# Attention's product with v as twelve 32-column float32 matmuls per pair of heads

## The edit

v is one float32 tile without ones in it, for all units, and `ones` is a tile of 32 columns. For each unit, eight matmuls multiply 32 columns of v (two heads, two halves of the 64 head columns, two halves of the keys) with exp, and write to rows 0, 32, 64 and 96 of `o_ps`. Four more multiply `ones` with exp and write the sums over 128 keys each to the four row blocks of the other half of the same bank. VectorE turns the sums straight from PSUM, adds the two halves of the keys, inverts, spreads and multiplies once over 128 rows. The steps `probs`, `den` and `v` of VectorE's list are gone, as are `probs` and `den` from ScalarE's and `probs` from GpSimd's; the other steps keep their order, and TensorE's list is as before. The rows of Wo are reordered on the host to match the order of the head columns.

```diff
-WHOLE_STEPS = [("v", 0)]
+WHOLE_STEPS = []
...
-        v = [sb(f"v_{half}", [128, JC, H // 2, 2, DH], F32 if ("v", half) in WHOLE else F32R) for half in range(2)]
-        v_rest = sb("v_rest", [128, JC, H, DH], F32R)
...
+        v = sb("v", [128, JC, H, DH])
...
+        ones = sb("ones", [128, 32])
...
+        inverse = sb("inverse", [128, T])
+        den_sum = sb("den_sum", [128, T // 32])
...
-                    for half in range(2):
-                        last = pool.memset(v[half][:, :, :, 1, :] if whole_v(half) else as_f32(v[half][:, :, :, 1, :]), 1.0)
-                    last.then_inc(ones_set, 1)
+                    pool.memset(ones[:, :], 1.0).then_inc(ones_set, 1)
...
-                elif what == "probs":
-                    pool.wait_ge(probs_hi, SCALAR_PROBS.index((b, k)) + 1)
-                    wait(pool, exp_done, b, k)
-                    pool.tensor_tensor(probs[1][:, k % 2, :, :, :], exp_s[:, k % 2, :, :, :],
-                                       as_f32(probs[0][:, k % 2, :, :, :]), ALU.subtract).then_inc(gpsimd_lo, 1)
...
-                    evac(v[half][:, j, :, 0, :], src.rearrange("p (h d) -> p h d", d=DH), v_hi)
-                elif what == "probs":
-
-                    wait(act, clipped, b, k)
-                    wait(act, pv_mm, b, k - 2)
-                    act.activation(probs[0][:, k % 2, :, :, :], s_ps[k % 2][:, :, :, :], ACT.Exp, scale=SCALE) \
-                        .then_inc(probs_hi, 1)
...
-                elif what == "den":
-
-                    wait(act, pv_mm, b, k)
-                    if b * NU + k // 2 >= 2:
-                        wait_o_lo(act, *divmod(b * NU + k // 2 - 2, NU))
-                    for h in range(2):
-                        last = act.activation(o_raw[64 * h:64 * h + 64, k % 4, :], o_ps[k % 2][64:128, h, :], ACT.Copy)
-                    last.then_inc(den_copied, 1)
...
                 elif what == "apply":
-                    half = k // 4
-                    wait_v(pe, b, 1 + 2 * half)
+                    wait(pe, v_hi, b, 1 + 2 * (k // 4))
                     wait(pe, o_normed, b, k - 2)
-                    heads = [v[half][:, :, 2 * (k % 4) + h, :, :].rearrange("p j a d -> p j (a d)") for h in range(2)]
-                    if whole_v(half):
-                        wait(pe, exp_done, b, k)
+                    if b == 0 and k == 0:
+                        pe.wait_ge(ones_set, 1)
+                    wait(pe, exp_done, b, k)
+                    for j in range(JC):
+                        for d in range(2):
+                            for h in range(2):
+                                rows = slice(64 * d + 32 * h, 64 * d + 32 * h + 32)
+                                pe.matmul(o_ps[k % 2][rows, 0, :], v[:, j, 2 * k + h, 32 * d:32 * d + 32],
+                                          exp_s[:, k % 2, h, j, :], start=j == 0, stop=False, skip_group_check=True)
+                    for j in range(JC):
                         for h in range(2):
-                            for j in range(JC):
-                                last = pe.matmul(o_ps[k % 2][:, h, :], heads[h][:, j, :], exp_s[:, k % 2, h, j, :],
-                                                 start=j == 0, stop=j == JC - 1)
-                        last.then_inc(pv_mm, 1)
-                        continue
-                    pe.wait_ge(probs_hi, SCALAR_PROBS.index((b, k)) + 1)
-                    for part in range(2):
-                        for h in range(2):
-                            for j in range(JC):
-                                pe.matmul(o_ps[k % 2][0:DH if part else 2 * DH, h, :],
-                                          v_rest[:, j, 2 * k + h, :] if part else heads[h][:, j, :],
-                                          probs[0][:, k % 2, h, j, :], start=part + h + j == 0, stop=False,
-                                          skip_group_check=True)
-                    if (b, k) in VECTOR_PROBS:
-                        pe.wait_ge(vector_lo, VECTOR_PROBS.index((b, k)) + 1)
-                    else:
-                        pe.wait_ge(gpsimd_lo, GPSIMD_PROBS.index((b, k)) + 1)
-                    for h in range(2):
-                        for j in range(JC):
-                            last = pe.matmul(o_ps[k % 2][:, h, :], heads[h][:, j, :], probs[1][:, k % 2, h, j, :],
-                                             start=False, stop=j == JC - 1, skip_group_check=True)
+                            rows = slice(64 * j + 32 * h, 64 * j + 32 * h + 32)
+                            last = pe.matmul(o_ps[k % 2][rows, 1, :], ones[:, :], exp_s[:, k % 2, h, j, :],
+                                             start=False, stop=True, skip_group_check=True)
                     last.then_inc(pv_mm, 1)
...
-                elif what == "probs":
-                    dve.wait_ge(probs_hi, SCALAR_PROBS.index((b, k)) + 1)
-                    wait(dve, exp_done, b, k)
-                    sub(probs[1][:, k % 2, :, :, :], exp_s[:, k % 2, :, :, :], probs[0][:, k % 2, :, :, :], vector_lo)
                 elif what == "norm":
 
-                    slot = k % 4
-                    wait(dve, den_copied, b, k)
-                    dve.transpose(den_T[:, :], o_raw[:, slot, :]).then_inc(den_turned, 1)
+                    wait(dve, pv_mm, b, k)
+                    dve.transpose(den_T[:, :], o_ps[k % 2][:, 1, :]).then_inc(den_turned, 1)
                     wait(dve, den_turned, b, k)
-                    dve.reciprocal(den_inv[:, :], den_T[:, 0:T:32]).then_inc(inverted, 1)
+                    for blocks in range(2):
+                        last = dve.tensor_tensor(den_sum[64 * blocks:64 * blocks + 64, :], den_T[0:64, 0:T:32],
+                                                 den_T[64:128, 0:T:32], ALU.add)
+                    last.then_inc(den_added, 1)
+                    wait(dve, den_added, b, k)
+                    dve.reciprocal(den_inv[:, :], den_sum[:, :]).then_inc(inverted, 1)
                     wait(dve, inverted, b, k)
-                    dve.transpose(o_raw[:, slot, :].rearrange("p (a b) -> p a b", b=32),
+                    dve.transpose(inverse[:, :].rearrange("p (a b) -> p a b", b=32),
                                   den_inv[:, :, None].to_broadcast([128, T // 32, 32])).then_inc(inv_spread, 1)
                     wait(dve, inv_spread, b, k)
-                    for h in range(2):
-                        rows = slice(64 * h, 64 * h + 64)
-                        last = dve.tensor_tensor(o_raw[rows, slot, :], o_ps[k % 2][0:64, h, :], o_raw[rows, slot, :],
-                                                 ALU.mult)
-                    last.then_inc(o_normed, 1)
+                    if b * NU + k // 2 >= 2:
+                        wait_o_lo(dve, *divmod(b * NU + k // 2 - 2, NU))
+                    dve.tensor_tensor(o_raw[:, k % 4, :], o_ps[k % 2][:, 0, :], inverse[:, :], ALU.mult) \
+                        .then_inc(o_normed, 1)
...
-                elif what == "v":
-                    half, j = divmod(k, 2)
-                    wait(dve, v_hi, b, k)
-                    heads = slice(8 * half, 8 * half + 8)
-                    sub(v_rest[:, j, heads, :], src.rearrange("p (h d) -> p h d", d=DH), v[half][:, j, :, 0, :], v_lo)
...
-        "Wo": chunks(a["L0_xattn_Wo"], 2),
+
+        "Wo": chunks(a["L0_xattn_Wo"].reshape(-1, 2, 2, 32, D).transpose(0, 2, 1, 3, 4).reshape(INNER, D), 2),
```

More of the change, by code:

```diff
@@ L91, in gated_cross_attention_and_lora_ffn @@
     WHOLE = WHOLE_STEPS
[L92 to L95, removed]
     VECTOR_O = [(b, u) for what, b, u in VECTOR if what == "o"]
@@ L112, in gated_cross_attention_and_lora_ffn @@
             c_in = [full.enter_context(nc.sbuf_tensor(f"c_in{b}", [128, KC * M + 2], F32)) for b in range(B)]
-            exp_s = full.enter_context(nc.sbuf_tensor("exp_s", [128, 2, 2, JC, T], F32))
         w_lo = {n: sb(n + "_lo", s, F32R) for n, s in SHAPES.items()}
         c_lo = [sb(f"cT_lo{b}", [128, KC * M + 2], F32R) for b in range(B)]
-        probs_lo_part = sb("probs_lo_part", [128, 2, 2, JC, T], F32R)
         with ExitStack() as projections:
@@ L132, in gated_cross_attention_and_lora_ffn @@
         cT = [(sb(f"cT_hi{b}", [128, KC, M], F32R), of_context(c_lo[b])) for b in range(B)]
-        probs = sb("probs_hi_part", [128, 2, 2, JC, T], F32R), probs_lo_part
+        exp_s = sb("exp_s", [128, 2, 2, JC, T])
         gate_in = sb("gate_in", [128, KC, GA])
@@ L195, in gated_cross_attention_and_lora_ffn @@
         xT_hi, x2T_hi = event("xT_hi", 1), event("x2T_hi", 1)
-        probs_hi, exp_done, den_copied = event("probs_hi", NP), event("exp_done", NP), event("den_copied", NP)
+        exp_done, den_added = event("exp_done", NP), event("den_added", NP)
         o_hi, downT_ready, inter_hi = event("o_hi", NU), event("downT_ready", 1), event("inter_hi", 4)
-        q_lo, k_lo, v_lo = event("q_lo", NG), event("k_lo", NG), event("v_lo", 4)
+        q_lo, k_lo = event("q_lo", NG), event("k_lo", NG)
```

(16 more changed lines are left out.)

## The computation

```python
q = x @ Wq                                  # x after a layernorm
k, v = split(context @ Wkv)
sim = einsum('bhid,bhjd->bhij', q, k) * SCALE
sim = clip(where(mask, sim, -max), -5.0, 5.0)
attn = softmax(sim)
out = einsum('bhij,bhjd->bhid', attn, v)    # the product that the change touches
x = x + tanh(g_xattn) * (out @ Wo + bo)
x = x + tanh(g_ffn) * lora_ffn(layernorm(x))  # 8 experts, top 1
```

## Where the time went without the edit

| | |
|---|---|
| time, median of 3 runs | 131.59 us (130.65 to 131.94) |
| the profiled execution: its time, its span on the slowest core | 131.4 us, 129.1 us |
| granted TensorE clock, all cores | 0.998 to 1.0 |
| busy: VectorE | 90.7 us (70%) |
| busy: ScalarE | 76.4 us (59%) |
| busy: GpSimd | 64.5 us (50%) |
| weight loads on TensorE (overlap its matmuls) | 113.8 us (88%) |
| chain that ended last: TensorE, VectorE, DMA, GpSimd, ScalarE | 69%, 9%, 7%, 6%, 4% |

### Profiler output for the unedited kernel

One profiled execution on the slowest core, in us unless ns is written; L12 is line 12 of the kernel. 1 busy time (PEld: TensorE's weight loads), 2 busy tenths in 40 slices (PEclk: granted clock), 3 DMA queues, 4 the chain that ended last, 5 costly groups with the idle time before them and its releaser, 6 DMA issues.

```text
span 129.1 us, 2560 instructions; the slowest of 8 cores (127.8 to 129.1 us)
## 1 busy us (share of the span) xinstructions
PE 122.6 (95%) x966; PEld 113.8 (88%) x966; DVE 90.7 (70%) x192; ACT 76.4 (59%) x124; POOL 64.5 (50%) x63
## 2 busy tenths in 40 slices
PE   5976999999999999999999999999999999999991
PEld 5974997789989989999889998999899999999991
DVE  0335885269979959789999689899998985270711
ACT  3143758836878988859866656997797101103400
POOL 4230099870730699992169306799963706000000
PEclk9999999999999999999999999999999999999999
DMA  3989998800000000000003900000000000110011
GB/s 90 208 239 345 347 331 220 252 24 0 5 3 0 3 5 0 0 0 0 5 0 94 364 11 5 0 0 0 0 5 0 0 0 8 41 41 0 0 41 41
DMA packets 3883, 8.80 MB, mean 68 GB/s; under 512 B 560, under 2 KB 1072, under 8 KB 3872
## 3 DMA queue, kind: packets, MB, share of 16 engines
q1 hardware_dynamic: 3872, 8.65, 21.8%
HBM read 8.13 MB, written 0.52 MB: 67 GB/s over the span
## 4 chain that ended last, share of the span: by engine, by line
PE 69%; DVE 9%; DMA 7%; POOL 6%; ACT 4%; issue 2%; SPq 2%; DVEq 0%; ACTq 0%
PE o_ps L590 8%; DMA wk_in<-in_Wk 7%; PE s_ps L577 6%; PE g_ps L682 6%; PE o_ps L598 4%; PE g_ps L524 4%; POOL wv_lo L373 4%; PE g_ps L537 4%; PE g_ps L532 4%; PE s_ps L658 3%; PE g_ps L686 3%; PE g_ps L658 3%; DVE s_ps L783 3%; PE g_ps L554 2%; PE o_ps L608 2%; PE g_ps L547 2%
## 5 line engine op out<-in xcount | busy, mean ns | idle before, releaser
L783 DVE SCALAR_TENSOR_TENSOR s_ps<-s_ps,bound 128x1024 f32<-128x1024 f32 x16 | 19.4, 1227 | 4.7 <-PE s_ps L577 4.6
L390 POOL TENSOR_TENSOR probs_lo_part<-exp_s,probs_hi_part 128x1024 fp32r<-128x1024 f32 x7 | 16.9, 2415 | 5.5 <-ACT exp_s L457 5.5
L457 ACT ACTIVATE exp_s<-s_ps 128x1024 f32<-128x1024 f32 x16 | 16.4, 1023 | 0.1
L590 PE MATMUL o_ps<-exp_s,v 128*128 128x256 f32 x64 | 15.3, 382 | 0.0
L465 ACT ACTIVATE o_raw<-o_ps 64x256 f32<-64x256 f32 x32 | 12.2, 381 | 5.2 <-PE o_ps L590 3.8
L802 DVE TENSOR_TENSOR o_raw<-o_ps,o_raw 64x256 f32<-64x256 f32 x32 | 13.3, 417 | 0.8
L590 PEld LDWEIGHTS o_ps<-exp_s,v 128*128 128x128 f32 x64 | 11.7, 189 | 1.7
L395 POOL TENSOR_TENSOR oT_lo<-o_raw,oT_hi 128x512 fp32r<-128x512 f32 x7 | 9.0, 1293 | 5.9 <-ACT oT_hi L415 5.9
L452 ACT ACTIVATE probs_hi_part<-s_ps 128x1024 fp32r<-128x1024 f32 x8 | 8.2, 1026 | 2.0 <-DVE s_ps L783 1.9
L373 POOL TENSOR_TENSOR wv_lo<-wv_in,wv_hi 128x1024 fp32r<-128x1024 f32 x2 | 4.8, 2418 | 7.7 <-ACT wv_hi L415 7.7
L694 DVE TENSOR_TENSOR kT_lo<-g_ps,kT_hi 128x512 fp32r<-128x512 f32 x8 | 5.5, 690 | 3.5 <-ACT kT_hi L415 3.4
(11 more groups left out here) (141 smaller groups left out, 349.7 us busy)
## 6 DMA issues: line engine op xcount, KB each, us to landing
wq_in<-in_Wq SPq DMA_DIRECT2D x4, 256.0 KB, 9.5
wk_in<-in_Wk SPq DMA_DIRECT2D x4, 256.0 KB, 9.1
wv_in<-in_Wv SPq DMA_DIRECT2D x2, 512.0 KB, 9.9
wi_in<-in_wi SPq DMA_DIRECT2D x2, 512.0 KB, 9.3
wf_in<-in_wf SPq DMA_DIRECT2D x2, 512.0 KB, 10.3
wo_in<-in_Wo SPq DMA_DIRECT2D x2, 512.0 KB, 14.1
c_in<-in_ctxT SPq DMA_DIRECT2D x2, 257.0 KB, 9.7
x_s<-in_x SPq DMA_DIRECT2D x2, 256.0 KB, 6.4
```

What stands on the lines that cost most here:

```text
L390: pool.tensor_tensor(probs[1][:, k % 2, :, :, :], exp_s[:, k % 2, :, :, :], as_f32(probs[0][:, k % 2, :, :, :]), ALU.subtract).then_inc(gp ...
L457: act.activation(exp_s[:, k % 2, :, :, :], s_ps[k % 2][:, :, :, :], ACT.Exp, scale=SCALE) \
L590: last = pe.matmul(o_ps[k % 2][:, h, :], heads[h][:, j, :], exp_s[:, k % 2, h, j, :], start=j == 0, stop=j == JC - 1)
L783: dve.scalar_tensor_tensor(s, s, -LIMIT, limit.to_broadcast([128, 2 * JC, T]), ALU.max, ALU.min).then_inc(clipped, 1)
```

## On the chip

Slower: a run takes 4.0% more time than it did.

| | before | after |
|---|---|---|
| median of 4 runs | 131.76 us (130.65 to 132.74) | 136.94 us (135.97 to 138.01) |
| ratio, with its 95% interval | | 1.0405 (1.0244 to 1.0567) |
| span of the profiled execution, slowest core | 129.1 us | 134.2 us |

The change made the kernel 4% slower. The ratio is taken from the fast runs; the slow run of each kernel, 132.74 and 137.71 us, is in the medians alone.

The account below looks back on a forecast made before the run. The prediction took TensorE to bound the kernel (busy 122.6 us). From 131.6 us it added 41.5 us for the new products and took off 25.2 us for the old, giving 147.9 us; with 1 us credited it predicted 147 us, range 129 to 151.

Parts of the forecast that it names:

- the product with v was taken to run two records deep, not four: TensorE's product with v: starts keep program order, second passes wait; 2.59 us a product, 41.5 us for sixteen.
- The term for the product: TensorE's product with v: 41.5 us for sixteen after the change, in place of 25.2 us before.
- all four blocks run at once: TensorE's product despite two passes: 1.30 us each, sixteen 20.7 us, kernel 127 us; faster by over 1% given 0.25.
- the loss that the scores show: Imperfect overlap of small operands in TensorE's scores, a factor of 1.15, which lifts 127 us to 130 us.
- The returns to full operands: TensorE leaving tiled matmuls: 0.2 us once after scores; a tiled product may pay it too, up to 3 us in all.
- the forecast's credit of 1 us: Work removed from GpSimd, ScalarE and the final multiplies: 1 us gained, for buffers that come free earlier.
- That the other engines' work is not on TensorE's path: GpSimd's subtractions, ScalarE's copies and exponentials, half the final multiplies: none on TensorE, so removing them is credited only 1 us.

## Review

### Why the prediction was wrong

The forecast was 147 us, slower, because of TensorE. The kernel did get slower, from 131.76 to 136.94 us, but for another reason, so that the direction came out as forecast is luck. **The main cause is the 32 small adds that VectorE makes over the two halves of the keys. Both their inputs are in SBUF, and an add that started while GpSimd was reading SBUF waited for the end of that instruction.** (SBUF is the on-chip memory of most tiles; those whose names end in `_ps` lie in PSUM, which TensorE writes.) On the slowest core ten of the 32 were held, and the 32 were busy 17.5 us for about 5.4 us of work. With the adds left out the kernel took 129.39 us. With most of GpSimd's subtractions, all those that ran beside the adds, and its bias additions replaced by fills, which read nothing, it took 129.37 us. With one input of each add in PSUM, computing the same, it took 130.92 us.

- **The step that failed: the product with v was taken to run two records deep, not four.** A record is one matmul instruction of the profile, and a float32 matmul has two. The forecast held that the two records on the same 32 columns make the matmuls behind them wait, so that only two of the four 32-column blocks overlap. A unit's product (one pair of heads) would then take 2.59 us, and sixteen 41.5 us. They took 1.43 us each, 22.9 us. One record at a time at 0.216 us would be 24 x 0.216 = 5.18 us, so on average 3.6 records ran at once; the starts come in fours, with 0.216 us from one four to the next. In a kernel that gives each block its four records with v in a row, the 16 of a unit took 1.02 us, against 1.00. A block's second record does not keep other blocks' records waiting. The Trainium skill, "TensorE: Matmul & The Clock Gate", The mechanism, says that matmuls start in strict program order; by that rule the forecast's pace would have held, and the measurement decides against it for float32 pairs over four column blocks.
- **The term for the product** thus has the other sign: 22.9 - 25.2 = -2.3 us where the forecast had +16.3.
- **The rival, "all four blocks run at once", 1.30 us a unit and 127 us, or 130 us with the loss that the scores show,** was right in its mechanism and near in its size: 1.43 us a unit, and 129.4 us once nothing is held.
- **What was not in the forecast at all: the adds.** The sum has no term for the new lines of the diff that add the two halves of `den_T`. That `den_T[0:64]` and `den_T[64:128]` are both SBUF, and that GpSimd, busy 64.5 us, mostly subtracts tiles in SBUF, was to be seen beforehand. In the kernel before, most of VectorE's two-input work on tiles reads one operand from PSUM, as in these two lines of its page:

```profile
L802 DVE TENSOR_TENSOR o_raw<-o_ps,o_raw 64x256 f32<-64x256 f32 x32 | 13.3, 417 | 0.8
L694 DVE TENSOR_TENSOR kT_lo<-g_ps,kT_hi 128x512 fp32r<-128x512 f32 x8 | 5.5, 690 | 3.5 <-ACT kT_hi L415 3.4
```

- **Which reads collide.** The Trainium skill, "SBUF — State Buffer", Who interferes with whom, says that a VectorE instruction with two SBUF inputs contends with a GpSimd instruction that reads SBUF, and not with one that only writes. The runs agree: held up to 2.37 us beside subtractions, 0.169 us at the median in the kernel with fills, 0.159 us with one input in PSUM.
- **How it reached the end.** VectorE's steps after an add came late, so output buffers, scores and transposes did. TensorE stood idle for 2.3 us in one place, on all eight cores. On three of them the granted clock was lower behind it (0.54 for 3.7 us on the slowest), and these ran 134.0 to 134.2 us where the others ran 131.9 to 133.0. Without holding the time is 7.5 us lower (136.94 - 129.39). About 5 us of that shows on cores that kept the clock, and up to 2 us came with the clock.
- **The returns to full operands** were noted at 0.2 us each, up to 3 us in all. They are real. The first four matmuls of the same projection, right behind the product, took 0.47 us before and 0.67 us after (chains of waits, before and then after):

```profile
33.11 0.47 PE g_ps L524 x4
```

```profile
31.63 0.67 PE g_ps L482 x4
```

- **What is left of the sum.** In TensorE's list 9 returns became 18, an estimated 1.8 us more. With -2.3 that is -0.5 us; the kernel without adds measured 2.2 us below the kernel before (1.6%, interval 0.7 to 2.5%). The rest, about 1.7 us, may be waits that the lighter engines ended; the forecast's credit of 1 us stands for that, and no run shows it.
- **That the other engines' work is not on TensorE's path** failed too: 95% busy on TensorE before the change did not mean that VectorE had slack. In the kernel before, the same 32 adds alone cost 22 us (153.57 against 131.58 us), of which the granted clock, 0.966 in the mean on the slowest core, accounts for 5 us at most by an estimate (0.034 of 150.8 us).

### What to carry to other kernels

Before counting an instruction's elements, ask in which memory each input lies, and what GpSimd reads at that time: an add of 8 elements per partition took 0.17 us or up to 2.4 us by that alone. A mean far from the median in a group of equal instructions is the sign; the other engine's timeline beside it shows the cause. Narrow float32 matmuls for four row blocks of a bank do run side by side, in either order of the loops, but count 0.2 us for each return to full operands. With no add held the whole change was worth little: 1.6% with the adds left out, and nothing that could be measured with one input in PSUM, which costs VectorE 16 more turns (ratio 0.996, 0.991 to 1.002).

### What the hardware showed beyond that

- Float32 matmuls for four row blocks ran 3.6 deep on average: 24 records of 32 columns took 1.43 us, where eight records of 128 columns took 1.73 us, both over 256 moving columns. Scores of two 64-row halves ran 24 records of fp32r in 1.63 us.
- The price of being held isn't in proportion to what is held: 12 us of holding cost 7.5 us in the changed kernel. In the kernel before, 18 us of holding and the adds' own 5.4 us cost 22 us, with TensorE's mean clock at 0.966.
- The same 2.3 us of idleness on TensorE was followed by a lower granted clock on three of eight cores (mean clock 0.985) and not on the other five (0.998 to 1.0). What decides it isn't shown.
